# Mamba block and FP4 feed-forward on eight cores: FFN steps moved a group ahead, the last group's C products split over GpSimd, VectorE and TensorE, and B and C transfers reordered

## What was changed

- SyncE: two of C's four diagonal stores are issued ahead of the first spread of B's rows, two behind it; each store has a semaphore of its own, so the load of the first diagonals waits for one store, and the fourth spread of B's rows for no more than that one.
- FFN: the block maxima, scale and reciprocal stand in group 1, the first scaling on GpSimd and the step of ScalarE in front of group 3, VectorE's two rounding steps in group 3 (were in 4), GpSimd's second scaling in the middle of group 5's products (was behind them), `move_hq` in ScalarE's group 5 (was 6).
- The first half's y: ScalarE copies it behind its group 5 (was 4), TensorE turns it back behind the turns of group 5 (was in the middle of group 4), and VectorE's `gate_0` stands behind the first scan of group 6 (was behind the last of group 5).
- Last group: GpSimd multiplies states 0 and 1 by C, VectorE states 2 and 3, the last in two parts; TensorE adds all four to y through the identity. GpSimd's product of C's rows with silu(z), its addition of two products, VectorE's two additions and eight output matmuls on them go.
- GpSimd's second u stands ahead of its first u*B. One pair of warming matmuls fewer.

```diff
...
         c_rows_loaded = sem("c_rows_loaded")
-        c_stored = sem("c_stored")
+        c_stored = [sem(f"c_stored{sg}") for sg in range(NSG)]
         c_loaded = [sem(f"c_loaded{r}") for r in range(2)]
...
         multiplied = sem("multiplied")
-        added_p = sem("added_p")
+        multiplied_p = sem("multiplied_p")
         y_joined = sem("y_joined")
-        c_gated = sem("c_gated")
         gated = sem("gated")
...
+            def store_c(sg):
+                s0 = STATES + SG * sg
+                sp.dma_start(c_diagonal(sg), bc_rows[s0:s0 + SG, :].rearrange("s (k o) -> s k o", o=OFFS)
+                             ).then_inc(c_stored[sg], 16)
...
             sp.dma_start(bc_dram, bc_rows[:, :]).then_inc(bc_stored, 16)
+            sp.wait_ge(c_zeroed, 16)
+            store_c(0)
+            store_c(1)
             sp.wait_ge(bc_stored, 16)
             spread(b_rows[:, SG:2 * SG, :], SG, b_loaded[1])
-            sp.wait_ge(c_zeroed, 16)
-            for sg in range(NSG):
-                s0 = STATES + SG * sg
-                sp.dma_start(c_diagonal(sg), bc_rows[s0:s0 + SG, :].rearrange("s (k o) -> s k o", o=OFFS)
-                             ).then_inc(c_stored, 16)
+            store_c(2)
+            store_c(3)
             spread(b_rows[:, 2 * SG:3 * SG, :], 2 * SG, b_loaded[2])
-            sp.wait_ge(c_stored, 16 * NSG)
+            sp.wait_ge(c_stored[0], 16)
             sp.dma_start(c_diag[:, 0:1, :], c_dram[:, 0:1, :]).then_inc(c_loaded[0], 16)
             spread(b_rows[:, 3 * SG:4 * SG, :], 3 * SG, b_loaded[3])
+            for sg in range(1, NSG):
+                sp.wait_ge(c_stored[sg], 16)
             sp.dma_start(c_diag[:, 1:4, :], c_dram[:, 1:4, :]).then_inc(c_loaded[1], 16)
...
                 expo(n, 0)
-                if n == 6:
+                if n == 5:
                     move_hq(0)
...
                     act.copy(gateT[:, :], gu_bank[:, 0:HID]).then_inc(moved_gu, 1)
-                if n == 6:
+                if n == 5:
                     move_hq(1)
...
                     move_turned(n - 1, 1)
-                if n == 4:
+                if n == 3:
                     move_turned(n - 1, 2)
                     move_turned(n - 1, 3)
-                if n == 6:
+                if n == 5:
                     move_hq(2)
...
                     silus()
-                elif n == 4:
-                    move_yT(0)
-                elif n < 7:
+                elif n != 3 and n < 7:
                     move_turned(n - 1, 2)
                     move_turned(n - 1, 3)
+                if n == 1:
+                    move_down()
                 if n == 2:
-                    move_down()
-                if n == 3:
                     act.wait_ge(qh_p, 1)
                     step_of(act, powers[:, :], qh_f).then_inc(qh_s, 1)
+                if n == 5:
+                    move_yT(0)
             move_yT(1)
...
-            def times_c(j):
-                if j == 0:
-                    dve.wait_ge(c_rows_loaded, 16 * PAIRS)
-                if j == 2:
-                    dve.wait_ge(c_gated, 1)
+            def times_c(j, cols):
+                dve.wait_ge(c_rows_loaded, 16 * PAIRS)
                 dve.wait_ge(scan_done, SG * (STEPS - 1) + j + 1)
-                dve.tensor_tensor(prod[:, j, :], hs[(STEPS - 1) % 3][:, TOK * j:TOK * j + TOK], c_rows[:, j, :], ALU.mult
-                                  ).then_inc(multiplied, 1)
+                dve.tensor_tensor(prod[:, j, cols], hs[(STEPS - 1) % 3][:, TOK * j:TOK * j + TOK][:, cols], c_rows[:, j, cols],
+                                  ALU.mult).then_inc(multiplied, 1)
...
                         move_up()
-                    if n == 5 and j == 3:
+                    if n == 6 and j == 0:
                         gate_0()
-                    if n == 7 and j == 1:
-                        times_c(0)
-                        times_c(1)
-                    if n == 1 and j % 2 == 1:
-                        largest_hid(j // 2)
-                    if n == 2 and j == 1:
+                    if n == 7 and j == 2:
+                        times_c(2, slice(0, TOK))
+                    if n == 1 and j < 2:
+                        largest_hid(j)
+                    if n == 1 and j == 2:
+                        dve.wait_ge(qh_v, 2)
+                        small_scale(dve, h_scale, qh_max).then_inc(qh_v, 1)
                         dve.wait_ge(qh_v, 3)
                         dve.reciprocal(qh_rcp, h_scale).then_inc(qh_v, 1)
+                    if n == 1 and j == 3:
                         dve.wait_ge(qh_v, 4)
                         small_shrink(dve, h_rcp, qh_rcp).then_inc(qh_v, 1)
-                    if n == 4 and j == 0:
+                    if n == 3 and j == 0:
                         dve.wait_ge(qh_s, 1)
                         step_up(dve, qh_f, powers[:, :]).then_inc(qh_v, 1)
-                    if n == 4 and j == 2:
+                    if n == 3 and j == 2:
                         dve.wait_ge(qh_v, 6)
...
                         times_up(t)
-                if n == 1:
-                    dve.wait_ge(qh_v, 2)
-                    small_scale(dve, h_scale, qh_max).then_inc(qh_v, 1)
             seq = [slice(SEQ * b, SEQ * b + SEQ) for b in range(SEQS)]
-            times_c(2)
-            times_c(3)
-            dve.wait_ge(multiplied, 4)
             for b in range(SEQS):
-                dve.tensor_tensor(prod[:, 2, seq[b]], prod[:, 2, seq[b]], prod[:, 3, seq[b]], ALU.add).then_inc(multiplied, 1)
+                times_c(3, seq[b])
             dve.wait_ge(y_joined, 1)
...
                         pool.wait_ge(scan_done, SG * (n - 3) + 2 * (p + 1))
+                    if n == 3 and p == 1:
+                        pool.wait_ge(qh_v, 5)
+                        pool.wait_ge(turned_down, 1)
+                        by_block(pool, qh_f, hid_f, h_rcp).then_inc(qh_p, 1)
+                    if n == 5 and p == 1:
+                        pool.wait_ge(qh_v, 7)
+                        by_block(pool, qh_f, qh_f, h_scale).then_inc(qh_p, 1)
                     pool.tensor_tensor(dbx[n % 3][:, 2 * p:2 * p + 2, :], u[:, half, :].unsqueeze(1).broadcast_to([P, 2, TOK]),
...
+            pool.wait_ge(dt_done, 2)
+            pool.tensor_tensor(u[:, 1, :], dt[:, 1, :], x_in[:, 1, :], ALU.mult).then_inc(u_done[1], 1)
             for n in range(1, STEPS):
                 times_b(n)
-                if n == 1:
-                    pool.wait_ge(dt_done, 2)
-                    pool.tensor_tensor(u[:, 1, :], dt[:, 1, :], x_in[:, 1, :], ALU.mult).then_inc(u_done[1], 1)
-                if n == 3:
-                    pool.wait_ge(qh_v, 5)
-                    pool.wait_ge(turned_down, 1)
-                    by_block(pool, qh_f, hid_f, h_rcp).then_inc(qh_p, 1)
-                if n == 5:
-                    pool.wait_ge(qh_v, 7)
-                    by_block(pool, qh_f, qh_f, h_scale).then_inc(qh_p, 1)
-            pool.wait_ge(moved["z"], 2)
             pool.wait_ge(c_rows_loaded, 16 * PAIRS)
-            pool.tensor_tensor(c_rows[:, 2:4, :], c_rows[:, 2:4, :], silu_z[:, 1, :].unsqueeze(1).broadcast_to([P, 2, TOK]),
-                               ALU.mult).then_inc(c_gated, 1)
-            pool.wait_ge(multiplied, 2)
-            pool.tensor_tensor(prod[:, 0, :], prod[:, 0, :], prod[:, 1, :], ALU.add).then_inc(added_p, 1)
+            for j in range(2):
+                pool.wait_ge(scan_done, SG * (STEPS - 1) + j + 1)
+                pool.tensor_tensor(prod[:, j, :], hs[(STEPS - 1) % 3][:, TOK * j:TOK * j + TOK], c_rows[:, j, :], ALU.mult
+                                   ).then_inc(multiplied_p, 1)
...
+            def add_to_y(j, cols, start=False, stop=False):
+                return pe.matmul(y_ps[0][:, cols], lhsT=ident[:, :], rhs=prod[:, j, cols], start=start, stop=stop,
+                                 skip_group_check=True)
+            def join_products():
+                for j in range(2):
+                    pe.wait_ge(multiplied_p, j + 1)
+                    add_to_y(j, slice(0, TOK), start=(j == 0))
...
-                pe.wait_ge(added_p, 1)
-                pe.matmul(y_ps[0][:, :], lhsT=ident[:, :], rhs=prod[:, 0, :], start=True, stop=False, skip_group_check=True)
+                pe.wait_ge(multiplied, 1)
+                add_to_y(2, slice(0, TOK))
                 pe.wait_ge(yT_moved, 2)
                 for o in range(4):
-                    last = pe.matmul(y_last[:, o], lhsT=yT[:, o * P:o * P + P], rhs=ident[:, :], start=False, stop=(o == 3),
-                                     skip_group_check=True)
+                    pe.matmul(y_last[:, o], lhsT=yT[:, o * P:o * P + P], rhs=ident[:, :], start=False, stop=False,
+                              skip_group_check=True)
+                for b in range(SEQS):
+                    pe.wait_ge(multiplied, b + 2)
+                    last = add_to_y(3, slice(SEQ * b, SEQ * b + SEQ), stop=(b == SEQS - 1))
```

(38 more changed lines are left out.)

## The computation

```python
xn = layernorm(x)                                   # per core 512 tokens x 128
x_in, z = split(xn @ in_proj_w.T)                   # 256 channels each
x_in = silu(causal_conv4(x_in) + conv_b)
delta_in, B, C = split(x_in @ x_proj_w.T)           # 256, 16, 16
dt = softplus(delta_in @ dt_proj_w.T + dt_proj_b)
h_t = exp(dt_t * A) * h_{t-1} + dt_t * B_t * x_t    # 256 channels x 16 states, 256 tokens in order
y_t = sum_over_states(h_t * C_t) + D * x_t
mamba = (y * silu(z)) @ out_proj_w.T
# fp4(v): per 16 values scale = max|v|/6, each value rounded to 0,.5,1,1.5,2,3,4,6 times scale
hid = silu(fp4(xn) @ fp4(w_gate).T) * (fp4(xn) @ fp4(w_up).T)      # 352 wide
out = x + mamba + fp4(hid) @ fp4(w_down).T
```

## Where the time went without the edit

| what | value |
|---|---|
| median of 3 runs | 88.07 us (87.85 to 90.54) |
| the profiled execution | 88.02 us, span 86.0 us on the slowest core (81.7 to 86.0) |
| VectorE busy | 72.1 us, 84% of the span |
| TensorE busy | 70.2 us, 82% |
| GpSimd busy | 59.9 us, 70% |
| ScalarE busy | 58.8 us, 68% |
| chain that ended last | GpSimd 28%, DMA 28%, VectorE 19%, issuing of DMAs 11% |
| TensorE clock granted | full in all 40 slices |
| 30 scans recorded | 34.9 us, 1205 ns each |

### Profiler output for the unedited kernel

How to read it: one execution, slowest core, us unless ns; L and a number is a source line. 1 busy time by engine, 2 the same in 40 slices (tenths; PEclk the granted TensorE clock), 3 DMA queues, 4 the chain that set the end, 5 groups by cost and what they waited for, 6 DMA issues and landing times.

```text
span 86.0 us, 1544 instructions; the slowest of 8 cores (81.7 to 86.0 us)
## 1 busy us (share of the span) xinstructions
PE 70.2 (82%) x588; PEld 47.1 (55%) x588; DVE 72.1 (84%) x101; ACT 58.8 (68%) x99; POOL 59.9 (70%) x37
## 2 busy tenths in 40 slices
PE   2997696896849998989949997996769998974960
PEld 2344264441334466828708766841758897962860
DVE  0376499999699999999999827999987999999950
ACT  5014984989819999878789898653799999760000
POOL 5700026196995699992399999999999999945000
PEclk9999999999999999999999999999999999999999
DMA  0878990000127689756994000292000000000004
GB/s 19 224 160 185 288 420 19 0 0 0 31 63 204 235 207 311 96 134 241 386 396 198 6 0 0 74 307 107 8 0 0 0 0 8 0 0 0 0 0 122
DMA packets 6258, 9.56 MB, mean 111 GB/s; under 512 B 1510, under 2 KB 4556, under 8 KB 6124
## 3 DMA queue, kind: packets, MB, share of 16 engines
q1 hardware_dynamic: 6252, 9.48, 35.4%
HBM read 8.07 MB, written 1.41 MB: 110 GB/s over the span
## 4 chain that ended last, share of the span: by engine, by line
POOL 28%; DMA 28%; DVE 19%; SPq 11%; issue 9%; PE 2%; DVEq 0%; POOLq 0%
POOL dbx L706 22%; DMA b_rows<-bc_rows_dram 13%; DMA c_diag_dram<-bc_copies 7%; POOL fp_quotients L230 6%; DMA fp_values<-in_L_ffn_w_down 6%; DVE conv_x L507 4%; DVE hs L574 3%; DVE dbx L590 2%; SPq L312 2%; SPq L305 2%; DMA bc_rows_dram<-bc_copies 2%; PE misc_ps L897 2%; SPq L294 2%; DVE ffn_scale L229 2%; DVE u L544 2%
## 5 line engine op out<-in xcount | busy, mean ns | idle before, releaser
L706 POOL TENSOR_TENSOR dbx<-u,b_rows 128x1024 f32<-128x1024 f32 x14 | 35.7, 2584 | 4.7 <-DMA b_rows<-bc_rows_dram 4.7
L574 DVE TENSOR_TENSOR_SCAN hs<-dA_ps,dbx 128x512 f32<-128x512 f32 x30 | 34.9, 1205 | 3.4 <-ACT dA_ps L341 3.3
L341 ACT ACTIVATE dA_ps<-dt,A_col 128x510 f32<-128x510 f32 x30 | 20.5, 695 | 6.2 <-DVE hs L574 6.1
L742 PE MATMUL turn_ps<-ident,hs 128*128 128x128 f32 x112 | 16.1, 286 | 4.2 <-DVE hs L574 3.1
L742 PEld LDWEIGHTS turn_ps<-ident,hs 128*128 128x128 f32 x112 | 13.8, 195 | 8.9 <-DVE hs L574 6.8
L348 ACT COPY hT<-turn_ps 128x512 f32<-128x512 f32 x28 | 15.1, 593 | 1.2 <-PE turn_ps L742 0.9
L771 PE MATMUL misc_ps<-ident 128*128 128x512 f32 x20 | 9.4, 603 | 0.0
L230 POOL TENSOR_TENSOR fp_quotients<-fp_values,ffn_scale 128x1120 f32<-128x1120 f32 x1 | 2.1, 2099 | 8.6 <-DVE ffn_scale L228 8.6
L765 PE MATMUL y_ps<-hT,c_diag 128*32 128x128 f32 x224 | 7.5, 278 | 0.0
L788 PE MATMUL misc_ps<-ident 128*128 128x512 f32 x8 | 5.9, 883 | 1.5 <-POOL ident L669 1.5
L765 PEld LDWEIGHTS y_ps<-hT,c_diag 128*32 128x32 f32 x224 | 6.1, 141 | 0.7 <-issue 0.2
(11 more groups left out here) (137 smaller groups left out, 124.6 us busy)
## 6 DMA issues: line engine op xcount, KB each, us to landing
b_rows<-bc_rows_dram SPq DMA_DIRECT2D x10, 512.0 KB, 6.7
c_diag_dram<-c_diag SPq DMA_DIRECT2D x1, 1024.0 KB, 5.7
c_diag<-c_diag_dram SPq DMA_DIRECT2D x1, 768.0 KB, 12.1
x_sb<-in_L_attn_x SPq DMA_DIRECT2D x1, 256.0 KB, 2.8
in_nat<-in_L_attn_in_proj_w SPq DMA_DIRECT2D x1, 256.0 KB, 4.3
dtw_nat<-in_L_attn_dt_proj_w SPq DMA_DIRECT2D x1, 256.0 KB, 5.2
xp_nat<-in_L_attn_x_proj_w SPq DMA_DIRECT2D x1, 256.0 KB, 5.4
c_diag<-c_diag_dram SPq DMA_DIRECT2D x1, 256.0 KB, 6.4
```

The source lines that it names most:

```text
L341: act.activation(cols(dA_bank(m)[:, :]), cols(dt[:, half, :]), ACT.Exp, scale=A_col[:, half, s:s + 1]).then_inc(exp_done, 1)
L574: dve.tensor_tensor_scan(out=hs[n % 3][:, TOK * j:TOK * j + TOK], data0=dA_bank(m)[:, :], data1=dbx[n % 3][:, j, :], initial=0.0, op0=ALU. ...
L706: pool.tensor_tensor(dbx[n % 3][:, 2 * p:2 * p + 2, :], u[:, half, :].unsqueeze(1).broadcast_to([P, 2, TOK]), b_rows[:, SG * sg + 2 * p:SG ...
L742: last = pe.transpose(turn_ps[q % 2][:, o * P:o * P + P], cols[:, 4 * q + o, :], ident[:, :])
```

## Timing with the edit

New time over old: 1.0487, so slower.

The changed kernel takes 92.16 us (91.86 to 92.36) where the one before took 87.96 us in the same comparison: ratio 1.0487, 95% interval 1.0439 to 1.0534. It is slower by 4.2 us. The prediction was 87.0 us. Times in this document are medians of all executions, and the ratios leave out those few in which some cores ran slower at a lower granted TensorE clock, so a ratio need not equal the quotient of its two times.

A forecast was written before the change was run, and what follows sets the result against it. With GpSimd freed, VectorE and ScalarE, alternating by two banks, were to set the pace. 88.07 + 1.5 - 4.3 + 1.4 = 86.7 us, taken as 87.0 for further semaphore delays; range 85.4 to 88.9 us.

The forecast's parts named there:

- 1.5 us lost: Before the last group's scans: 4.2 us of new waits against 2.10 + 0.65 us of old waits, 1.5 us lost.
- 2.9 us won: After group 7's second scan, to the last gating: 4.3 us won, about 1.4 us of it lost again.
- GpSimd sets the pace before: From 42 us GpSimd sets the pace; most of its 3.01 us wait goes, and VectorE and ScalarE take over.
- The wait around ScalarE's rounding step: VectorE's 2.10 us wait at 52.04: about 1.3 us returns a group earlier, the 1.38 us step standing between two exponentials.
- The three copies of the turned hidden values: ScalarE's group 5: the copies now meet no slack, an estimated 1.4 us lost.
- The copy of the first half's y behind ScalarE's group 5: ScalarE's copy ahead of group 6's first exponential; the forecast counted no cost for it.
- gate_0, put at 1.5 us: VectorE's gating of the first half's y waits for a turn behind two copies of group 5: about 1.5 us more.
- The last group, put at 4.3 us won and 1.4 lost again: At the end, VectorE sheds slow products and 0.76 us of additions: 4.3 us won, about 1.4 lost to TensorE's adding.
- As the last product must pass TensorE before gating: Last group: with GpSimd's products added ahead of the last state sum, a reason for losing about 1.4 us again.
- The two slow products of 3.51 us: VectorE's last group: they move to GpSimd, whose products overlap scans; 1.26 us of products stay.
- The rival that was named for the slow side: gate_0 and hidden copies each 1.5 us costlier, B's first rows delayed behind C's stores: about 90 us; slower by over 2%, 0.12.

## Looking back

### Why the prediction was wrong

The forecast was 87.0 us, 1 us faster; the kernel takes 92.16 us, 4.2 us slower. The main cause is the order of work in groups 3 to 6: the feed-forward's steps a group earlier, and gate_0 (VectorE's gating of the first half's y) placed where TensorE can't yet have turned y. With these moves alone the kernel took 93.89 us against 89.02 (ratio 1.0549), while the reordered transfers alone took 87.31 (0.9782) and the new last group alone 89.02 (1.0002).

The traces of the slowest cores divide at the end of group 7's second scan. Up to there the forecast had 1.5 us lost, and 5.2 were. From there to the last gating it had 2.9 us won, and 1.0 was. And that 1.0 isn't the new last group's: with the old one put back into the changed kernel the stretch took 5.33 us, with the new one 6.60, before the change 7.57. So 5.2 us are lost to the new order, 2.2 won because GpSimd now finishes before VectorE's last products, and 1.3 lost again to the new last group.

Step by step:

- GpSimd sets the pace before, and freeing it moves the pace to VectorE and ScalarE: right. Its wait for the fourth spread of B fell from 3.01 to 1.48 us, and it ends up idle for 5.82 us. Part of the pace went to TensorE too: VectorE waits for it 2.80 us at gate_0 and 2.01 us at the end.
- The wait around ScalarE's rounding step, put at 1.3 us a group earlier: 2.58 us on the slowest core, 1.15 on the core with a span of 87.8 us. The forecast looked at the step's own length and left out what feeds it. GpSimd's scaling now stands right behind the first product from the fourth spread of B, and ScalarE's step behind that; on the slowest core the scaling ended at 45.76 us and the step began at 45.83. With the transfers left as before, the same wait was 4.11 us.
- The three copies of the turned hidden values, put at 1.4 us: 1.85 us, as the third copy also waited 0.46 us for its turn. Moved back to group 6, with gate_0 later, they still cost 1.39 us there, so the place was not the whole of it.
- The copy of the first half's y behind ScalarE's group 5, which the forecast put at nothing: 0.34 us at group 6's first scan. It stayed when the copies of hidden values left group 5.
- gate_0, put at 1.5 us: 2.80 us. The forecast counted a turn and two copies of group 5, and not the state sum of group 4 (1.04 us) that stands between the turns in TensorE's order. With gate_0 behind group 6's last scan the kernel took 90.61 us (ratio 1.0171, against 1.0440 and 1.0487 for the changed kernel); 0.7 us of the wait came back at a scan and 0.6 us at the join.
- The last group, put at 4.3 us won and 1.4 lost again: this single step failed most. "As the last product must pass TensorE before gating" took one product into account, but all four pass, at about 1 us each. With the new last group alone TensorE was busy for 7.90 us of the 7.90 us before the last gating, and VectorE waited 3.05 us with its products done. With gate_0 and the copies moved, putting the old last group back brought 89.93 us down to 87.92, level with the kernel before (88.10).
- The two slow products of 3.51 us, which the forecast took as work that has to move to another engine: they were one product of 2.91 us and one of about 0.7, and the slow one ran beside GpSimd's own multiplication of C's rows, which began 0.06 us before it:

```profile
73.64 2.42 POOL L723 TENSOR_TENSOR b_rows<-b_rows,silu_z 128x1024 f32<-128x1024 f32 x1
```

On another core, where GpSimd's multiplication was nearly over, the two took 1.54 us; in the changed kernel with the old last group, where it was over long before, 1.27 us. So freeing GpSimd won these 2.2 us with nothing moved, and the forecast booked them to the move. The Trainium skill, in "GPSIMD Engine Reference", section 1. Specifications, says that GpSimd shares its SBUF interfaces with VectorE and that the contention meets VectorE's instructions with two SBUF inputs; the trace agrees, 2.91 us beside GpSimd against 0.66 to 0.69 alone. For an fp32 addition "VectorE: DVE Perf Modes" of the Trainium skill, section The TRN2 errata, gives a formula; an estimate from it for an undisturbed product of 512 elements is 0.691 us, and the trace has 0.69.

The rival that was named for the slow side had two right places, gate_0 and the hidden copies, each at 1.5 us more than the forecast. gate_0 took 1.3 us more, the copies 0.45. The rival left the last group's 2.9 us and the early wait's 1.3 as they were, so its 90 us fell short as well. It also blamed B's first rows, delayed behind C's stores; the kernel with the transfers alone has that order too, and it was faster.

How much of the early wait is TensorE's clock, which was down for 3.8 us just before it (below), can be bounded: on the slowest core the step began 0.07 us after GpSimd's scaling ended, so at most that much. A core that kept the clock at 1.00 in this stretch waited 2.12 us, with its step waiting for GpSimd:

```profile
45.43 1.38 ACT L236 ACTIVATE powers<-fp_quotients 128x1408 bf16<-128x1408 f32 x1 [0.87 <-POOL fp_quotients L229]
```

On a third core, where the scaling ended at 45.26 us and the step began at 45.84 behind copies that waited for slow turns, the clock's part is an estimated 0.5 us. What stays open is why B's rows land so much later on some cores than on others.

### What to carry to other kernels

Taking the engine that sets the pace off the path pays only as far as the next one has slack; count the next engine's whole queue, in its own order, between the event that starts it and the one that is waited for, not only the instruction that delivers. Before work is moved because an instruction is slow, look at what runs beside it: the 3.51 us were 1.27 us as soon as GpSimd was out of the way. Work moved from a busy engine to TensorE in its last stretch is not free because it is "only a matmul with the identity": four fp32 products of 512 columns took 4.1 us here. A short instruction that consumes another engine's result belongs where that result is surely there; three scans later gate_0 waited for nothing.

### What the runs showed of the hardware that was not expected

- TensorE's clock fell in a few stretches and not on every core. The gap on the changed kernel's slowest core, and its granted clock by stretch (stretch, length, busy time of PE, PEld, DVE, ACT, POOL, then the granted clock, DMA share, GB/s):

```profile
40.46 1.17 PE L738 MATMUL turn_ps<-ident,hs 128*128 128x128 f32 x8 [1.76 <-DVE hs L580]
```

```profile
38.70:41.50 2.80, 1.04 (x8) 0.97 (x8) 2.80 (x4) 1.61 (x4) 1.32 (x2) 1.00 0.94 380
41.50:45.30 3.80, 3.80 (x43) 3.36 (x42) 3.62 (x4) 2.60 (x5) 3.80 (x2) 0.55 0.80 324
45.30:48.00 2.70, 2.70 (x17) 1.62 (x19) 0.17 (x1) 2.65 (x4) 2.70 (x2) 1.00 0.06 18
```

TensorE had been idle for 1.76 us; then the granted clock was 0.55, close to the lower level of 1.2 GHz. Eight turns took 1.93 us there and 1.17 us elsewhere, a state sum 1.83 against 1.04. "TensorE: Matmul & The Clock Gate" of the Trainium skill, section What's actually happening, has throttling as the default that activity releases; the idle time ahead of the drop fits. The core with a span of 87.8 us had the same 1.76 us of idle time and kept its clock at 1.00, so the idle time alone doesn't decide it.

- The cores of one run differ by more than a single part of the change is worth (81.7 to 86.0 us before), and this goes with B's arrival: on the four cores at 82 us GpSimd stood idle for 0.33 to 0.67 us before the products of group 3, on the four at 85 to 86 us for 2.14 to 3.05 us. On one core of each four the profile names a scan, not the transfer, as what ended that time.
- GpSimd held VectorE up, or did not, by how their work happened to meet. In the kernel before, one VectorE product took 2.91 us on the slowest core because it began just behind a GpSimd multiplication; four cores had this and four did not, and from the end of group 7's second scan to the last gating they took 7.6 and 5.6 us.
